# A two-layer transformer kernel: binary feed-forward in three 16-bit pieces, and a new order of steps in the rotary cross attention

### Which function is being tuned?

```python
def _L0_xattn_ref(q, k, v, W_q, W_k, W_v, W_o):        # 16 heads of 16, 375 context rows
    Q = (q @ W_q.T).reshape(B, T_q, N_HEADS, D_K).transpose(0, 2, 1, 3)
    K = (k @ W_k.T).reshape(B, T_k, N_HEADS, D_K).transpose(0, 2, 1, 3)
    V = (v @ W_v.T).reshape(B, T_k, N_HEADS, D_K).transpose(0, 2, 1, 3)
    Q, K = apply_rope(Q, cos_q, sin_q), apply_rope(K, cos_k, sin_k)
    attn = jax.nn.softmax(jnp.einsum('bhqd,bhkd->bhqk', Q, K) / scale, axis=-1)
    out = jnp.einsum('bhqk,bhkd->bhqd', attn, V).transpose(0, 2, 1, 3).reshape(B, T_q, D_MODEL)
    return out @ W_o.T

def _L1_ffn_ref(x, w1, b1, w2, b2):                    # w1 is 1024 x 256, w2 is 256 x 1024
    def _binarize(w):
        alpha = jnp.mean(jnp.abs(w), axis=1, keepdims=True)
        return alpha * jnp.sign(w)
    h = jnp.einsum('bsd,hd->bsh', x, _binarize(w1)) + b1
    h = jax.nn.gelu(h, approximate=False)
    return jnp.einsum('bsh,dh->bsd', h, _binarize(w2)) + b2
x = _layernorm(x + _L0_xattn_ref(x, ctx, ctx, W_q, W_k, W_v, W_o))
x = _layernorm(x + _L1_ffn_ref(x, w1, b1, w2, b2))
```

### Which lines change?

In the binary feed-forward the weights become signs in bfloat16, and x and the hidden values are split into three bfloat16 pieces each (first, second of the rest, third), so that each product is three bfloat16 matmuls into the same float32 sum. ScalarE takes the first piece, VectorE the rest, GpSimd the second, VectorE the third. PSUM and the pieces have two or three buffers; x is turned four sequences ahead, the matmuls up run two ahead, and the output's norm a turn behind. The loads, the signs and the mean of the first weight move into the relative cross attention: the loads into its second half, the signs and the mean on VectorE into its last five turns. The last weight's rows are loaded there too, behind the first signs, into the same place as the raw first weight. The GELU table is touched once at the start of the block.

In the rotary cross attention the small steps move to other turns: the projection of q and the turning of x three turns earlier (to turns 0 and 3), the rotation of q two turns earlier, back and oT one turn later (to 2 and 3), the output projection two turns later (to turn 1), with their steps on the other engines, and the prefetches are spread over turns. In the sparse attention the second load of context groups goes in front of the loads of x.

```diff
--- before.py
+++ after.py
@@ -1254,21 +1253,22 @@
             b, i = n // NQ, n % NQ
             if is_quad(n + LEAD):
                 pairs += [("query", n + LEAD, 0), ("query", n + LEAD, 1)]
-            if i == 1 and is_batch(b - 1):
+            if i == 0 and is_batch(b + 3):
+                miscs += [("q", b + 3)]
+            if i == 1 and is_batch(b - 2):
+                miscs += [("out", b - 2)]
+            if i == 2 and is_batch(b - 1):
                 miscs += [("back", b - 1)]
-            if i == 2 and is_batch(b - 1):
-                miscs += [("oT", b - 1)]
             if i == 2 and is_batch(b + 3):
                 pairs += [("k", b + 3, 0)]
-                miscs += [("x", b + 3)]
             if i == 3 and is_batch(b + 1):
                 miscs += [("max", b + 1)]
-            if i == 3 and is_batch(b + 3):
-                miscs += [("q", b + 3)]
+            if i == 3 and is_batch(b - 1):
+                miscs += [("oT", b - 1)]
+            if i == 3 and is_batch(b + 4):
+                miscs += [("x", b + 4)]
             if i == 3 and is_batch(b + 1):
                 pairs += [("v", b + 1, 0)]
-            if i == 3 and is_batch(b - 1):
-                miscs += [("out", b - 1)]
             if is_quad(n):
                 pairs += [("key", n, 0), ("key", n, 1)]
         pair_of, misc_of = {u: i for i, u in enumerate(pairs)}, {u: i for i, u in enumerate(miscs)}
...
-                if n == 2:
-                    for to, source in prefetch:
-                        sp.dma_start(to, source).then_inc(prefetched, 16)
+                if n >= NQ and n % 2 == 1 and n // 2 - NQ // 2 < len(prefetch):
+                    to, source = prefetch[n // 2 - NQ // 2]
+                    sp.dma_start(to, source).then_inc(prefetched, 16)
                 if i == 0 and is_batch(b + 2):
                     place_k(b + 2)
                 if i == 0 and is_batch(b + CONTEXTS) and b >= 0:
                     load_context(b + CONTEXTS)
...
@@ -1482,21 +1482,22 @@
                     turn_max(b + 1)
                 if is_quad(n + LEAD):
                     scores_by_query(n + LEAD)
-                if i == 1 and is_batch(b - 1):
+                if i == 0 and is_batch(b + 3):
+                    project_q(b + 3)
+                if i == 1 and is_batch(b - 2):
+                    project_out(b - 2)
+                if i == 2 and is_batch(b - 1):
                     turn_back(b - 1)
-                if i == 2 and is_batch(b - 1):
-                    turn_output(b - 1)
                 if i == 2 and is_batch(b + 3):
                     project_k(b + 3)
-                    project_xT(b + 3)
-                if i == 3 and is_batch(b + 3):
-                    project_q(b + 3)
+                if i == 3 and is_batch(b - 1):
+                    turn_output(b - 1)
+                if i == 3 and is_batch(b + 4):
+                    project_xT(b + 4)
                 if i == 3 and is_batch(b + 1):
                     project_v(b + 1)
                 if is_quad(n):
                     scores_by_key(n)
-                if i == 3 and is_batch(b - 1):
-                    project_out(b - 1)
                 if is_quad(n - 1):
                     weigh_values(n - 1)
...
@@ -1654,16 +1657,16 @@
                     row_max(n + LEAD, 1)
                     if (n + LEAD) % NQ == 3:
                         add_old((n + LEAD) // NQ)
-                if i == 0 and is_batch(b - 2):
+                if i == 1 and is_batch(b - 2):
+                    add_residual(b - 2)
+                if i == 2 and is_batch(b - 1):
+                    normalise(b - 1)
+                if i == 2 and is_batch(b + 3):
+                    turn_q(b + 3)
+                if i == 3 and is_batch(b - 2):
                     norm.apply(nc, dve, b - 2)
-                if i == 1 and is_batch(b - 1):
-                    normalise(b - 1)
-                if i == 0 and is_batch(b + 2):
-                    turn_q(b + 2)
                 if i == 3 and is_batch(b + 3):
                     turn_k(b + 3)
-                if i == 3 and is_batch(b - 1):
-                    add_residual(b - 1)
 
         @block.gpsimd
...
+                if n >= QUADS // 2 and n % 4 == 0 and (n - QUADS // 2) // 4 < len(prefetch):
+                    to, source = prefetch[(n - QUADS // 2) // 4]
+                    sp.dma_start(to, source).then_inc(prefetched, 16)
+            sp.wait_ge(signs_ready, 2)
+            to, source = binary["rows_load"]
+            sp.dma_start(to, source).then_inc(prefetched, 16)
+            sp.wait_ge(prefetched, 16 * (len(prefetch) + 1))
...
+            def take_signs(i, w, sign, half):
+                done = 2 * i + half
+                dve.wait_ge(prefetched, 16 * len(prefetch))
+                wait(dve, signs_ready, done)
+                these = slice(half * HID, (half + 1) * HID)
+                nc.vector.tensor_scalar(binary["negative"][:], flat(w)[:, these], 0.0, None, ALU.is_lt).then_inc(
+                    negative_ready, 1)
+                dve.wait_ge(negative_ready, done + 1)
+                nc.vector.scalar_tensor_tensor(flat(sign)[:, these], flat(w)[:, these], 0.0, binary["negative"][:],
+                                               ALU.is_gt, ALU.subtract).then_inc(signs_ready, 1)
+
...
+                if n == QUADS - 1:
+                    take_signs(0, binary["w1"], binary["sign1"], 0)
+                if n == QUADS + 1:
+                    take_signs(0, binary["w1"], binary["sign1"], 1)
+                if n == QUADS + 2:
+                    take_mean()
+                if n == QUADS + 3:
+                    take_signs(1, binary["w2"], binary["sign2"], 0)
+                    take_signs(1, binary["w2"], binary["sign2"], 1)
...
+    PARTS, KEEP = 3, 3
+    X_KEEP = 3
...
             def up(b):
-                pe.wait_ge(xT_ready, b + 1)
+                pe.wait_ge(x_third, b + 1)
                 for m in range(FC):
                     if m % HALF == 0:
                         wait(pe, gelu_done, 2 * (b - 1) + m // HALF + 1)
                     for c in range(EC):
-                        last = nc.tensor.matmul(ps_h[m // HALF][:, m % HALF * S:(m % HALF + 1) * S],
-                                                w1[:, c, m * P:(m + 1) * P], xT[:, c, :],
-                                                start=(c == 0), stop=(c == EC - 1))
+                        for k in range(PARTS):
+                            last = nc.tensor.matmul(ps_h[m // HALF][:, m % HALF * S:(m % HALF + 1) * S],
+                                                    sign1[:, c, m * P:(m + 1) * P], x_parts[:, b % X_KEEP, k, c * S:(c + 1) * S],
+                                                    start=(c == 0 and k == 0), stop=(c == EC - 1 and k == PARTS - 1))
                     if m % HALF == HALF - 1:
                         last.then_inc(h_raw, 1)
 
             def down(b):
-                wait(pe, scaled, b)
+                wait(pe, scaled, b - 1)
                 for m in range(FC):
                     if m % HALF == 0:
-                        pe.wait_ge(gelu_done, 2 * b + m // HALF + 1)
-                    last = nc.tensor.matmul(ps_y[:S, 0:E], hidden[:, m, :], w2[:, m, :], start=(m == 0), stop=(m == FC - 1))
-                    if m % HALF == HALF - 1:
-                        last.then_inc(y_raw, 1)
+                        pe.wait_ge(third, 2 * b + m // HALF + 1)
+                    for k in range(PARTS):
+                        last = nc.tensor.matmul(ps_y[b % 2][:S, 0:E], parts[:, b % KEEP, k, m, :], sign2[:, m, :],
+                                                start=(m == 0 and k == 0), stop=(m == FC - 1 and k == PARTS - 1))
+                last.then_inc(y_raw, 1)
 
             turn_x(0)
-            pe.wait_ge(signs_ready, 1)
+            turn_x(1)
             up(0)
-            turn_x(1)
-            pe.wait_ge(signs_ready, 2)
+            turn_x(2)
+            up(1)
+            turn_x(3)
             pe.wait_ge(diag_ready, 1)
             pe.wait_ge(ones_ready, 1)
             nc.tensor.matmul(ps_w[:S, 0:E], ones[:, 0:S], alpha2_diag[:], start=True, stop=True).then_inc(row_raw, 1)
-
-            def body(b, next, after):
-                if next is not None:
-                    up(next)
-                if after is not None:
-                    turn_x(after)
+            for b in range(B):
+                if is_batch(b + 4):
+                    turn_x(b + 4)
+                if is_batch(b + 2):
+                    up(b + 2)
                 down(b)
-
-            staggered(pe, body)
 
         @block.scalar
...
+            def take_x(b):
                 act.wait_ge(xT_raw, b + 1)
-                wait(act, h_raw, 2 * b)
-                nc.scalar.copy(xT[:], ps_x[:, 0:EC * S].rearrange("p (c s) -> p c s", c=EC)).then_inc(xT_ready, 1)
-
-            def gelu(b):
-                for m in range(FC):
-                    if m % HALF == 0:
```

(198 more changed lines are left out.)

107 lines of the change are left out of this document (52 added, 55 removed).

### What did one profiled run look like?

One profiled execution on the slowest core, in us unless ns is written; L12 is line 12 of the kernel. 1 busy time (PEld: TensorE's weight loads), 2 busy tenths in 40 slices (PEclk: granted clock), 3 DMA queues, 4 the chain that ended last, 5 costly groups with the idle time before them and its releaser, 6 DMA issues. The chain is left out here.

```text
span 1914.0 us, 48607 instructions
## 1 busy us (share of the span) xinstructions
PE 1702.0 (89%) x16548; PEld 1277.1 (67%) x16548; DVE 1310.3 (68%) x4860; ACT 1000.8 (52%) x3354; POOL 762.4 (40%) x1377
## 2 busy tenths in 40 slices
PE   6999999999768899885998889569999999999698
PEld 5566666666445566554998677457777777776687
DVE  5799999999245555544887677357777777777322
ACT  3566666666223444344333455267676767674343
POOL 2344344344311111101111565166777777776122
PEclk9999999999879999997999999879999999999899
DMA  9533424323342222211100000356666666663200
GB/s 273 181 103 109 139 97 140 113 99 120 112 133 71 74 65 66 68 26 31 12 2 2 1 2 2 93 125 160 167 168 171 170 167 169 170 167 75 96 18 18
DMA packets 215931, 190.20 MB, mean 99 GB/s; under 512 B 148500, under 2 KB 190308, under 8 KB 215684
## 3 DMA queue, kind: packets, MB, share of 16 engines
q1 hardware_dynamic: 192964, 136.08, 25.9%
q10 hardware_dynamic: 22720, 51.00, 9.1%
HBM read 94.42 MB, written 76.28 MB: 89 GB/s over the span
## 5 line engine op out<-in xcount | busy, mean ns | idle before, releaser
L2507 POOL TENSOR_SCALAR l1xa_probs<-l1xa_probs,l1xa_inverse,l1xa_gain 112x282 f32<-112x282 f32 (+2 forms) x768 | 345.6, 471 | 167.9 <-DVE l1xa_inverse L2434 167.7
L1598 DVE TENSOR_REDUCE l0xa_less_old<-l0xa_ps_r 112x2 f32<-112x750 f32 x128 | 114.3, 935 | 117.9 <-PE l0xa_ps_r L1418 117.9
L2361 ACT ACTIVATE l1xa_probs<-l1xa_ps_s,l1xa_neg_max 112x282 f32<-112x282 f32 (+1 forms) x512 | 191.7, 385 | 0.0
L1142 POOL TENSOR_TENSOR l0sa_probs<-l0sa_kept,l0sa_exps 128x448 f32<-128x448 f32 x64 | 65.0, 1016 | 262.5 <-issue 190.8
L1086 DVE MATCH_REPLACE8 l0sa_left<-l0sa_top,l0sa_left 128x112 f32<-128x112 f32 x672 | 166.9, 258 | 0.7 <-issue 0.5
L2441 DVE COPY l1xa_probsT<-l1xa_ps_r 128x448 f32<-128x448 f32 x256 | 143.5, 616 | 23.6 <-PE l1xa_ps_r L2246 21.8
L2361 ACT ACTIVATE l1xa_probs<-l1xa_text,l1xa_neg_max 112x77 f32<-112x77 f32 x256 | 93.2, 364 | 118.2 <-DVE l1xa_neg_max L2426 118.2
L2246 PE MATMUL l1xa_ps_r<-all_ident,l1xa_probs 112*96 112x112 f32 (+2 forms) x1024 | 133.6, 276 | 19.4 <-DVE l1xa_probsT L2441 7.7
L896 PE MATMUL l0sa_ps_r<-l0sa_audio,ctxp_w_k_audio 128*128 128x282 f32 x512 | 138.4, 410 | 4.3 <-ACT l0sa_values L1038 4.1
L1084 DVE MAX8 l0sa_top<-l0sa_left 128x8 f32<-128x112 f32 x672 | 136.1, 261 | 0.4
L904 PE MATMUL l0sa_ps_r<-ctxp_w_v_audio,l0sa_audio 128*126 128x512 f32 (+1 forms) x288 | 135.7, 599 | 0.4
(11 more groups left out here) (270 smaller groups left out, 3996.1 us busy)
## 6 DMA issues: line engine op xcount, KB each, us to landing
scratch_k<-l0sa_keys SPq DMA_DIRECT2D x32, 750.0 KB, 4.1
l1xa_kT<-scratch_k ACTq DMA_DIRECT2D x64, 375.0 KB, 4.5
scratch_v_audio<-l0sa_values SPq DMA_DIRECT2D x32, 504.0 KB
scratch_rel<-l1xa_rel SPq DMA_DIRECT2D x32, 444.5 KB, 6.6
l1xa_v<-scratch_v_audio ACTq DMA_DIRECT2D x32, 384.0 KB
l1xa_skew<-scratch_rel SPq DMA_DIRECT2D x32, 269.5 KB, 3.5
scratch_spread<-l1xa_probs SPq DMA_DIRECT2D x64, 134.8 KB, 5.5
l0xa_context<-in_ctxT SPq DMA_DIRECT2D x16, 375.0 KB, 3.7
```

The source lines that it names most:

```text
L1598: nc.vector.tensor_reduce(less_old[:, b % 2, first:first + NQ + 1:NQ], banks(("query", n, half))[:S, :, 0:CTX], AX_X, ALU.max, negate=True ...
L2361: last = nc.scalar.activation(probs[:, n % PROBS, h, to:end], sources[j], ACT.Exp, bias=neg_max[:, n % 2, j, h:h + 1], accum_out=total[:, ...
L2507: last = nc.gpsimd.tensor_scalar(at, at, inverse[:, n % 2, j, h:h + 1], gain[:, j:j + 1], ALU.mult, ALU.mult)
```

### What were the times without the change?

| | |
|---|---|
| median of three runs | 1918.6 us (1914.16 to 1919.35) |
| the profiled execution: its own time, its span | 1915.82 us, 1914.0 us |
| busy share PE, PEld, DVE, ACT, POOL | 89%, 67%, 68%, 52%, 40% |
| l0xa by engine, 600 to 800 us from the start: PE, DVE, ACT busy | 177.5, 111.2, 81.9 of 200 us |
| last vector store of x of l1xa begins, first DMA of l1ff issued | 1773.26, 1774.69 us |
| first TensorE matmul up of l1ff, last store of x on VectorE begins | 1783.74, 1911.27 us |
| GELU of 128x112 on ACT (four take 1.46 us) | 444 ns each |
| DVE copy of 128x448 float32 out of PSUM (four take 2.22 us) | 616 ns each |
| ACT copy of 128x448 out of PSUM | 538 ns |
| DVE sum or product of 112x256; GpSimd copy of 112x256 | 424 ns; 397 ns |
| GpSimd product with a scalar 112x77, 112x282 | 468, 591 ns |
| DVE signs of one 128x2048 weight: compare, then combine | 1227 and 2292 ns |
| DVE mean absolute value of one 128x2048 weight | 2279 ns |
| idle DVE in the last turns of l1xa before its output projection ends | 5.17 us |

### What was predicted before the run?

TensorE was taken to pace the last block, with idle TensorE in the rotary attention; 1918.6 - 30 - 8 + 1 - 16 gave about 1865 us, 1847 to 1887 us in 8 of 10 cases.

### Did it help?

The kernel now needs 2.7% less time.

| | before | after |
|---|---|---|
| median | 1916.4 us (1913.2 to 1919.4, 4 runs) | 1862.6 us (1859.3 to 1869.5, 4 runs) |
| ratio | | 0.9726, 95% interval 0.9697 to 0.9756 |
| span of the profiled execution | 1914.0 us | 1857.5 us |

A forecast was written before the change was run, and what follows sets the result against it.

The forecast's parts named there:

- The main cause: Binary feed-forward: three bfloat16 matmuls per float32 product cut TensorE from 7.41 to 5.2 us a sequence; staggered lists mostly cover waits.
- The turn of that block: Binary feed-forward: 5.5 us a sequence, a gain of 1.9 x 16 = 30 us.
- VectorE's 4.9 us: Binary feed-forward, per sequence: four 448-column passes (2.2 us), two of 224 (0.8 us) and the norm (1.9 us).
- The start of that block: Binary feed-forward prologue: loses loads and signs, keeps x-piece chain, second mean and slow first TensorE pass; 8 us won.
- 1 us charged for the signs: Signs moved into the preceding block's drain: 9.5 us of VectorE, mostly in idle time, so 1 us lost.
- TensorE's first pass: Binary feed-forward prologue: a slow first pass of TensorE stays, already allowed for in the 8 us won.
- The rotary attention: Rotary cross attention: query projection (1.15 us) fills the 1.12 us row-maxima hole; 1 us a sequence, 16 us won.
- Nothing for the earlier loads in the sparse attention: Sparse attention: the earlier loads are worth nothing that the forecast could see.
- The way to the other side: Binary feed-forward: pieces in series, 8.4 us a sequence, 16 us lost; about 1927 us without rotary gain; slower 0.02.
- the sum had 38: Binary feed-forward: the forecast's 30 us from its turns and 8 us from its prologue, before the 1 us charge.

### Why was the prediction right, and which of its terms were off?

The time, 1862.6 us, lies 2.4 us under the forecast of 1865, and the two causes are the ones named: cheaper matmuls in the binary feed-forward, and a projection that fills a wait of TensorE in the rotary attention. The forecast took 53 us off a kernel before of 1918.6 us, and 53.8 us were measured, from 1916.4. But three terms were off, in both directions, and cancelled.

- *The main cause: three bfloat16 matmuls in place of one float32 product, and the lists a turn apart.* Forecast were 5.2 us of TensorE a sequence instead of 7.41, from the pace of bfloat16 matmuls in another block. That held: 48 matmuls up take 2.53 us and 24 down 2.79 in the trace, and with one obstacle of VectorE removed the turn was 5.21 us. With the new binary feed-forward alone, and the sparse and the rotary attention as before, the kernel fell from 1914.0 to 1885.3 us, and that block from 142.6 to 111.9 us. This is the larger part of the measured 54 us. What the order of the lists is worth without the bfloat16 pieces was not tried; but before the change TensorE was busy for all 100 us from 1800 to 1900 us, so in the steady turns a new order alone had no idle time of TensorE to win.
- *The turn of that block: 5.5 us forecast, worth 30 us; measured 5.93 us in the steady turns, 1.49 x 16 = 24 us.* This is the term that was mis-sized. (The first and last turns are shorter than 5.93 us: from the first to the last matmul down, 111.1 us became 84.8, a gain of 26.3.) VectorE's 4.9 us were added up from prices of the kernel before, with nothing for GpSimd beside it. In this block GpSimd casts beside it, and the two hold each other up: VectorE's sum of two SBUF operands took 1150 ns instead of 425, GpSimd's cast of 128x224 1.50 us instead of 0.38, its power 1.03 us instead of 0.57. With one operand of that sum kept in PSUM, and nothing else changed, the sum took 424 ns beside the same casts, the turn 5.21 us, and the block 103.9 us instead of 111.9. (The time of the whole kernel, 1860.4 against 1862.6 us, is too uncertain to show these 8 us.) The Trainium skill, in "SBUF — State Buffer", section "SBUF: two separate sides", describes a port pair that VectorE and GpSimd share as "an exclusive lock, not a bandwidth split": a VectorE operation with two SBUF inputs and a GpSimd operation that reads SBUF both need it, and the one that starts first has it for its whole length. The trace agrees in what is held up: the sum starts 0.18 us after the first of the two casts and ends 0.27 us after the second, and it is free of them once it reads one SBUF input. It doesn't bear out who comes first: the cast of 128x224 is recorded 0.12 us ahead of two VectorE subtractions, and yet it ends 0.23 us after them.
- *The start of that block: 8 us won forecast, 1 us charged for the signs.* The first matmul up comes 6.6 us after the last norm statistics of the block in front, not 12.3, and the first matmul down 19.1 us after them, not 25.6: 6.5 us won; the end, from the last matmul down on, is 2.1 us longer, which the sum had left out. The charge was right: with the signs taken behind the relative attention instead of in its last turns, those turns ended 1.0 us sooner, and from the last weighted values to the end the kernel took 9.2 us more. As forecast, TensorE's first pass was slow: its 48 matmuls took 4.66 us, at a mean granted clock of 0.57 from 1752 to 1758 us (mostly the 1.2 GHz level), behind 2.20 us and 4.93 us in which TensorE had idled, against 2.53 us at 1.00 (2.4 GHz).
- *The rotary attention: 1 us a sequence, 16 us.* The steady sequence went from 20.77 to 19.88 us, 0.89 us, by the means named: the q projection stands where TensorE waited for row maxima. With that projection alone moved back into the last turn of a sequence, the wait of 1.11 us returned and the sequence took 20.76 us. The block as a whole gained more than forecast, 22.5 us in this trace and 17.8 us in two others. From its first to its last weighted values it went from 312.1 to 294.9 us, 17.2 us. With the q projection moved back that stretch took 306.3 us, so 10 to 12 of the 17.2 us are the projection's; about 5.5 us come from the other moved steps, in the block's first and last sequences, and no run tells from which. The rest is the start, which counted for nothing in the sum: the first weighted values came 3 to 6 us sooner in four traces, as the first x and q no longer stand behind the first context and the fills with ones. With the wait for the fills put back alone they came 56.3 us after the block in front instead of 49.3 to 52.5, in one trace. But they also came after 54.8 us with that wait gone and the q projection moved back, so the wait isn't the whole account of the start.
- *Nothing for the earlier loads in the sparse attention.* That held within the scatter: up to its last norm statistics it took 505.5 to 506.4 us in three traces without the moved load and 505.1 to 505.7 us in four with it; only the changed kernel's own trace has 503.2 us.
- *The way to the other side: the pieces run in series, 8.4 us a sequence.* It didn't come. ScalarE's GELU for one sequence runs while VectorE and GpSimd make the pieces of others, in a turn of 5.93 us.

The last block itself therefore gave 30.7 us where the sum had 38: 3.7 us less between its first and last matmul down, 1.5 less at its start, and 2.1 lost at its end. The rotary block gave 2 to 6 us more than the sum had, and the rest is the scatter of the attention blocks, up to 6 us from trace to trace for the same code. That the forecast hit to 2.4 us is in part luck.

Left open: why the start of the rotary block takes 49.3 us in one trace and 52.5 in another with the same code, and what the moved output projection and the other moved steps are worth by themselves, which was not tried.

### What carries over to other kernels?

Find the engine's hole first and the work to fill it second: an independent 1.15 us step stood in a 1.12 us wait for another engine, and without it nothing of the steady gain of 0.89 us a sequence was left, with not one operation made faster. When a change splits one engine's work over three, price each step beside the neighbour it will run with; here a sum over rows timed without that neighbour came out too low, 4.9 us for VectorE in a turn that took 5.93, where VectorE and GpSimd both worked from SBUF. And look for an operand that could stay in PSUM: here it cost nothing (the sum took 424 ns, as alone) and took one such wait away.

### What did the hardware show that was not expected?

In this block VectorE and GpSimd delayed each other by whole operations, in both directions: a cast of 128x224 took 1.50 us, four times its 0.38 us, beside two VectorE subtractions of together 1.15 us, and a VectorE sum of 425 ns took 1150 ns beside two casts of together 1.06 us. The VectorE product in front of it, with one operand in PSUM, took 0.41 to 0.42 us with or without the casts beside it.
